# Two-layer adaLN transformer: the opening's stacks, weight loads and row maxima in another order

### Which function is being tuned?

```python
mod = (_silu(L0_c) @ L0_wmod).reshape(L0_c.shape[0], 6, 1, -1)
sa, ca, ga, sb, cb, gb = ...                       # shifts, scales and gates of each batch
ga = (2 * (ga >= 0) - 1) * jnp.maximum(jnp.abs(ga), 0.25)
h = _layernorm(x) * (1 + ca) + sa
x = x + ga * attention(h)                          # causal, ALiBi, 16 heads of 16
h = _layernorm(x) * (1 + cb) + sb
x = x + gb * ffn(h)                                # silu(gate) * up, 1024 hidden
```

### Which lines change?

- All four stacks are issued one after another; the FFN weights go out after the gates, ahead of the x of batches 1 to 3.
- The rows of the modulations move to PSUM banks 2 to 6, and the first group's 32 units use banks 0 and 1 alone: 4 units, then 4 after each of the six products of the second modulation, then 4. The modulation rows are turned after the maxima.
- 11 units of the second group run before the first `km_scores`, and 3 instead of 4 between those of heads 1 to 7.
- ScalarE's high parts of the FFN weights move to head 8, GpSimd's low parts behind the second layer norm; the rows of the second group's maxima go out before the zero fill.

```diff
+FIRST_UNITS = 4
+EARLY_UNITS = 11
...
-            n, at = ((4, 0), (6, 1024))[layer]
+            n, at = ((4, 1024), (6, 2048))[layer]
...
-            stack(0, 0, 2)
-            sp.dma_start(wgate, chunks(wgate_d)).then_inc(s["in_ffn"], 16)
-            sp.dma_start(wup, chunks(wup_d)).then_inc(s["in_ffn"], 16)
-            sp.dma_start(wdown, chunks(wdown_d)).then_inc(s["in_ffn"], 16)
-            stack(0, 2, 4)
+            stack(0, 0, 4)
...
                 .then_inc(s["gates_in"], 16)
+            sp.dma_start(wgate, chunks(wgate_d)).then_inc(s["in_ffn"], 16)
+            sp.dma_start(wup, chunks(wup_d)).then_inc(s["in_ffn"], 16)
+            sp.dma_start(wdown, chunks(wdown_d)).then_inc(s["in_ffn"], 16)
             for b in range(1, B):
...
             sp.wait_ge(s["pre_pool"], 4)
+            max_rows(0, 1)
             for j in range(SLOTS):
                 sp.dma_start(rows_d[j * P:(j + 1) * P, :], zero_rows).then_inc(s["zfill"], 16)
-            max_rows(0, 1)
...
             third_max_part(0, 0)
+            pool.wait_ge(s["gates_in"], 32)
+            residual_bias(0, NT)
+            third_max_part(0, 1)
+            ln_pool(1)
             for i, (raw, high, low) in enumerate(w0_pieces):
                 pool.wait_ge(s["w_high"], i + 1)
                 gp.tensor_tensor(low, raw, high, ALU.subtract).then_inc(s["w_low"], 1)
-            pool.wait_ge(s["gates_in"], 32)
-            residual_bias(0, NT)
-            third_max_part(0, 1)
...
                     if first and h == HG:
                         max_parts(b, 1, 7)
+                        act.wait_ge(s["in_ffn"], 48)
+                        act.wait_ge(s["rows_kept"], 64)
+                        for raw, high, low in w0_pieces:
+                            ac.copy(high, raw).then_inc(s["w_high"], 1)
...
-            act.wait_ge(s["in_ffn"], 48)
-            for raw, high, low in w0_pieces:
-                ac.copy(high, raw).then_inc(s["w_high"], 1)
             max_parts(0, 0, 0)
...
+            head_maxima(0, 0, (0, 1), 0, FIRST_UNITS)
             dve.wait_ge(s["in_wo0"], 32)
             gate_rows(0)
...
+            head_maxima(0, 0, (0, 1), FIRST_UNITS, FIRST_UNITS + 24)
             gate_rows(1)
+            head_maxima(0, 0, (0, 1), FIRST_UNITS + 24, 32)
+            max_resid(0, 0, 0)
             dve.wait_ge(s["modT_ps"], 2)
             mod_out(0, 6)
             mod_out(1, 0)
-            head_maxima(0, 0, (0, 1, 4, 5), 0, 32)
-            max_resid(0, 0, 0)
...
-                for bank in ((0, 1), (2, 3, 4))[layer]:
+                for i, bank in enumerate(((2, 3), (4, 5, 6))[layer]):
                     for c in range(KE):
                         last = mm(ps[0:B, bank, :], scT[:, layer, c, :], wmod[layer][:, c, first:first + 512],
                                   start=(c == 0), stop=(c == KE - 1))
+                        if between is not None:
+                            between(KE * i + c)
...
+                    max_units(b, 1, (6, 7), 0, EARLY_UNITS)
                     km_scores(0)
-                    pe.wait_ge(s["a_vc"], 2 * b + 2)
-                    max_units(b, 1, (6, 7), 0, 4)
                     for h in range(1, HG):
-                        km_scores(h, lambda i, h=h: max_units(b, 1, (6, 7), 4 * h + i, 4 * h + i + 1))
+                        u = EARLY_UNITS + 3 * (h - 1)
+                        km_scores(h, lambda i, u=u: max_units(b, 1, (6, 7), u + min(i, 3), u + min(i + 1, 3)))
...
-            pe.wait_ge(s["a_h"], KE)
+            pe.wait_ge(s["a_r1"], 2)
             mod_rows(0)
-            pe.wait_ge(s["a_r1"], 3)
-            pe.wait_ge(s["in_mod2"], 16)
-            mod_rows(1)
-            pe.wait_ge(s["rows_plain"], 4)
-            pe.wait_ge(s["a_vc"], 2)
-            turn_mod_rows()
             pe.wait_ge(s["in_const"], 16 * 6)
             pe.wait_ge(s["preset"], 3)
-            pe.wait_ge(s["rows_gate"], 3)
+            max_units(0, 0, (0, 1), 0, FIRST_UNITS)
             pe.wait_ge(s["a_r1"], 4)
-            max_units(0, 0, (0, 1, 4, 5), 0, 32)
+            pe.wait_ge(s["a_vc"], 2)
+            pe.wait_ge(s["in_mod2"], 16)
+            mod_rows(1, lambda i: max_units(0, 0, (0, 1), FIRST_UNITS + 4 * i, FIRST_UNITS + 4 * i + 4))
+            max_units(0, 0, (0, 1), FIRST_UNITS + 24, 32)
             turn_max(0, 0, 0)
-            pe.wait_ge(s["a_r1"], 4)
+            pe.wait_ge(s["rows_plain"], 4)
+            turn_mod_rows()
             pe.wait_ge(s["modT_done"], 6)
```

More of the change, by code:

```diff
@@ L494, in _ @@
                 gp.tensor_tensor(low, raw, high, ALU.subtract).then_inc(s["w_low"], 1)
-            pool.wait_ge(s["gates_in"], 32)
-            residual_bias(0, NT)
-            third_max_part(0, 1)
             with pool.Fori(0, B - 1) as b:
-                ln_pool(2 * b + 1)
                 residual_bias(b + 1, NT * (2 * b + 2))
@@ L503, in _ @@
                 third_max_part(b + 1, 1)
-            ln_pool(2 * B - 1)
+                ln_pool(2 * b + 3)
             ln_pool(2 * B)
@@ L1386, in mod_columns, with mod_rows @@
                 last.then_inc(s["modT_ps"], 1)
-            def mod_rows(layer):
+            def mod_rows(layer, between=None):
                 first = (2 * E, 0)[layer]
-                for bank in ((0, 1), (2, 3, 4))[layer]:
+                for i, bank in enumerate(((2, 3), (4, 5, 6))[layer]):
                     for c in range(KE):
```

### What did one profiled run look like?

One profiled execution on the slowest core, in us unless ns is written; L12 is line 12 of the kernel. 1 busy time (PEld: TensorE's weight loads), 2 busy tenths in 40 slices (PEclk: granted clock), 3 DMA queues, 4 the chain that ended last, 5 costly groups with the idle time before them and its releaser, 6 DMA issues.

```text
span 1069.2 us, 16254 instructions
## 1 busy us (share of the span) xinstructions
PE 981.7 (92%) x5744; PEld 669.7 (63%) x5745; DVE 546.8 (51%) x1422; ACT 374.1 (35%) x673; POOL 229.1 (21%) x200
## 2 busy tenths in 40 slices
PE   6778999999999996999889989989999999999996
PEld 4245565556555653788777777867777655565664
DVE  2663665366536644264745664574565454233433
ACT  2245313531453153334634543453464121111110
POOL 4042100110011000013203301420330006345552
PEclk9879999999999999899999999999999999999998
DMA  8980900180028001220000000000030762422220
GB/s 222 207 238 12 109 1 3 21 98 1 1 27 91 2 2 56 102 89 1 2 1 1 20 0 0 0 20 0 0 138 2 261 230 79 114 65 81 74 67 11
DMA packets 49338, 65.42 MB, mean 61 GB/s; under 512 B 11117, under 2 KB 41716, under 8 KB 48774
## 3 DMA queue, kind: packets, MB, share of 16 engines
q1 hardware_dynamic: 45212, 56.38, 22.6%
q0 software_dynamic: 4080, 8.42, 2.6%
HBM read 42.88 MB, written 11.87 MB: 51 GB/s over the span
## 4 chain that ended last, share of the span: by engine, by line
PE 77%; DVE 9%; ACT 6%; issue 5%; DMA 1%; POOL 0%; DVEq 0%; SPq 0%; POOLq 0%; ACTq 0%
PE ps L1360 14%; PE ps L1691 10%; PE ps L1373 8%; PE ps L1868 7%; PE ps L1786 5%; PE ps L1885 4%; PE ps L1460 3%; PE ps L1440 3%; PE ps L1485 3%; PE ps L1674 2%; PE ps L1751 2%; PE ps L1418 2%; PE ps L1704 2%; PE ps L1333 2%; ACT arena L733 2%
## 5 line engine op out<-in xcount | busy, mean ns | idle before, releaser
L945 DVE TENSOR_REDUCE arena<-ps 128x1 f32<-128x512 f32 (+3 forms) x256 | 120.3, 489 | 64.2 <-PE ps L1442 62.7
L1691 PE MATMUL ps<-arena_parts,gates_bc_parts 128*128 128x512 f32 x384 | 108.6, 405 | 4.3 <-DVE arena L1105 3.8
L528 POOL TENSOR_TENSOR rnorm<-ssq,minus_half 128x8 f32<-128x8 f32 x32 | 52.7, 1647 | 257.8 <-DVE ssq L1098 257.8
L642 ACT ACTIVATE arena<-ps 128x1280 f32<-128x1280 f32 x64 | 77.6, 1235 | 75.5 <-PE ps L1487 75.1
L1360 PE MATMUL ps<-arena_parts,gates_bc_parts 128*128 128x512 f32 x256 | 86.9, 430 | 2.2 <-ACT arena_parts L592 1.9
L1440 PE MATMUL ps<-arena 99*128 99x512 bf16 (+3 forms) x256 | 80.4, 326 | 6.6 <-DVE arena L945 5.7
L1691 PEld LDWEIGHTS ps<-arena_parts,gates_bc_parts 128*128 128x128 f32 x384 | 69.3, 188 | 23.1 <-DVE arena L1105 9.3
L1868 PE MATMUL ps<-arena,gates_bc 128*128 x184 | 82.9, 593 | 0.6 <-ACT gates_bc L801 0.6
L1373 PE MATMUL ps<-WA,arena 128*128 128x256 f32 x256 | 73.5, 397 | 0.0
L852 DVE SCALAR_TENSOR_TENSOR utmp<-ps,gates_bc 128x256 f32<-128x256 f32 x64 | 26.9, 420 | 89.3 <-PE ps L1786 57.1
L1485 PE MATMUL ps<-arena 102*128 102x512 bf16 (+3 forms) x256 | 60.9, 307 | 11.1 <-ACT arena L642 5.8
(11 more groups left out here) (213 smaller groups left out, 1932.6 us busy)
## 6 DMA issues: line engine op xcount, KB each, us to landing
arena<-arena SPq DMA_DIRECT2D x96, 128.0 KB, 6.1
arena<-in_gu SPq DMA_DIRECT2D x8, 1024.0 KB, 13.9
WA<-in_dn SPq DMA_DIRECT2D x8, 512.0 KB, 12.9
routed_rows<-arena SPq DMA_DIRECT2D x23, 129.0 KB, 5.1
gates_bc<-routed_rows SPq DMA_DIRECT2D x23, 129.0 KB, 2.0
x_all<-in_x SPq DMA_DIRECT2D x4, 512.0 KB, 8.5
arena<-in_wkv SPq DMA_DIRECT2D x1, 2048.0 KB, 9.6
gates_bc<-mod_rows_kept SPq DMA_DIRECT2D x1, 2048.0 KB
```

Source lines behind the costliest of these rows:

```text
L528: gp.tensor_tensor(rnorm[:, u % 2, :], ssq[:, u % 2, :], minus_half[:, :], ALU.pow)\
L642: ac.activation(probs[:, h % 8, :], banks(3 * (h % 2), 3)[:, 0:KM], ACT.Exp, scale=float(D0) ** -0.5).then_inc(s["a_exp"], 1)
L945: v.reduce_max(rowmax[:, h:h + 1, qt], ps[:, banks_of[u % len(banks_of)], 0:(qt + 1) * P], AX_X)\
L1691: last = mm(ps[:, bank + half, :], h[:, c, t * P:(t + 1) * P], w[:, c, col + half * 512:col + half * 512 + 512], start=(i == 0), stop=(i = ...
```

### How fast was the old version?

| what | value |
|---|---|
| time, median of 3 runs (lowest to highest) | 1071.38 us (1070.12 to 1074.27) |
| profiled execution, its own time | 1071.05 us |
| its span in the trace | 1069.2 us |
| TensorE matmul busy | 981.7 us (92%) |
| VectorE, ScalarE, GpSimd busy | 546.8, 374.1, 229.1 us |
| row maxima L945, 256 of them | 120.3 us busy, 489 ns each |
| longest TensorE wait after the first 10 us of the opening (L1485, on a transfer) | 5.3 us |

### Faster or slower?

New time over old: 1.0091, so slower.

The changed kernel takes 1081.32 us (median of 4 runs, 1081.20 to 1082.16) against 1071.85 beside it: the ratio is 1.0091, with a 95% interval of 1.0079 to 1.0103, so it is slower by about 9.5 us. The profiled execution took 1081.2 us with a span of 1079.3. The kernel before was run again beside each set of experiments, with a median of 1070.94 beside the first four and 1071.37 beside the last two, so differences of less than about 1 us between sets are not read.

A forecast was written before the change was run, and what follows sets the result against it. No single engine was taken as the limit, but the opening's chain of transfers, VectorE row maxima and TensorE products. About 3 us of waiting for x, less 1 us given back, made 2 us slower: 1073 us, range 1066 to 1080.

The forecast's parts named there:

- The first units start near 34 us, some 4 sooner.: Opening: first maxima wait only for the first two stacks, so the first unit starts near 34 us, some 4 us sooner.
- Thirty-two maxima at 0.52 us, 3 us of gate rows, 2 of modulation products, 1 of low clock: First group on two banks: maxima 16.6 us plus 3, 2 and 1 make 23, ending at 57 us against 51.3.
- The eleven early units leave 21: Second group: eleven units fill the rows' travel, 21 remain for the heads, and it ends near 77 us, as before.
- The x behind the weights lands near 81 us: Transfer queue: 3 MB of FFN weights, 8 to 9 us, precede later batches' x; VectorE and context products stand about 3 us.
- A shorter second group may give back 1 us: End of the opening: the second group, with fewer units left among the heads, may return 1 us.
- The rival gain, 1067 us: Opening: modulation products hide wholly and 11 early units save their full 5.7 us, giving 1067 us; chance of faster 0.20.
- the sum that let the second group end near 77 as before: Second group: 32 maxima at 0.52 us plus about 3 us of turns and modulation columns, ending near 77 us.
- The forecast's way to a real loss: Opening: first group runs at the low clock and x lands past 84 us, giving 1079 us; chance of slower 0.23.

### Why was the prediction wrong?

The forecast was 1073 us, no real change, within 1066 to 1080. The measured time is 1081.32 us, slower by 9.5.

**The main cause** is the new arrangement of the first group's row maxima: two PSUM banks instead of four, the modulation products among the units, the gate rows between the maxima. (A unit is one score block on TensorE and its row maximum on VectorE; a group has 32.) With this part alone undone the changed kernel took 1072.17 us, 9.15 less; with this part alone made in the old kernel it took 1080.09 us, 9.15 more than before. The group's maxima went from 12.8 us, first to last, to 23.9. The gate rows' share (3.1 us) is read from the trace and was not run by itself.

Point by point:

- *The first units start near 34 us, some 4 sooner.* Too early. They started at 36.56, only 1.2 us sooner than before. The step took the end of the stacks from the rate of a window of 4 us. In windows of half a microsecond the old kernel's queue still moved 123 and 147 GB/s from 34 to 35 us and rose to 410 behind that, and the changed kernel issued its stacks 0.6 us later (21.08 against 20.46). That explains 1.6 of the 2.6 us; the rest is open.
- *Thirty-two maxima at 0.52 us, 3 us of gate rows, 2 of modulation products, 1 of low clock: 23 us, and the first group ends at 57.* It ended at 61.3: 2.6 us of that are the late start, 1.7 are this sum, which came to 24.7. The pace of 0.52 held inside a step (2.07 us for four), and the gate rows cost the 3 us that were forecast. The term that failed is the products, put at 2 us. Each holds TensorE for 0.96 us with the next unit behind it. Five of the six leave VectorE idle for 0.77 us, 3.9 in all; the sixth lies under gate rows. What the forecast also missed is where the products had stood: TensorE waited 6.6 us for the stacks in the changed kernel, a wait that the products had filled. With them ahead of the units again, still on two banks, the first unit started at 36.53 us, the group took 20.9 us instead of 23.9, and the kernel 1076.98 us, 4.3 less by the medians. In the profiled executions the first FFN began 4.9 us sooner, 1.6 of it because the context product described below kept its clock. A third bank gave 3.3 more by the medians, to 1073.69, but only 0.8 at the first FFN of the profiled executions, so its share is not settled.
- *The eleven early units leave 21, and the second group ends 20 us later near 77, as before.* It ended at 83.85. The filling works: from one turn of maxima to the next it takes 22.6 us against 26.0. But the forecast counted on 20. Its 32 maxima took 20.0 us (63.84 to 83.80) instead of 16.6. The granted clock was 0.50 from 60 to 72 us, the first eleven units took 2.28 us a four, and then VectorE stood 2.16 us until the next unit came, behind the scores of the first heads. How much of this the clock alone makes was not separated. With the first group put back the same 32 maxima also took 20 us, so this miss does not hang on the first group's arrangement.
- *The x behind the weights lands near 81 us, and VectorE stands 3 us.* The mechanism was right, its size off. The x landed at 86, most of that because the whole stretch was late, and VectorE waited 1.1 us. What was not forecast, and put at nothing, is the second blow: the second context product (attention weights times values), which is behind that wait, ran at the low clock, 3.98 us instead of 2.36. With x ahead of the weights the kernel took 1078.66 us, 2.7 less by the medians; in the traces the product ended 3.0 us sooner, 1.4 from its start and 1.6 from its clock.
- *A shorter second group may give back 1 us.* Nothing came back: from the start of the statistics of x to the second context product it took 2.96 us against 2.95.
- *The rival gain, 1067 us, if the products hide wholly and the early units save all they can.* The products were not hidden. But the early units and the stacks do save that much: with the first group as before and x ahead of the weights the kernel took 1066.83 us, 4.5 under the old one. With only the first group put back this gain was eaten by a wait for x of 2.6 us and a context product of 4.50 us instead of 2.36.

Added up, the forecast had the statistics of x start some 3 us later than before and 1 us given back. They started 8.0 us later (86.20 against 78.20), nothing was given back, and the low clock of the context product added 1.6: the 9.6 us that the first FFN begins late.

The failing step was the sum that let the second group end near 77 as before: its start came 2.6 us late, the first group's products cost 3.9 us instead of 2, and the second group's maxima 20.0 instead of 16.6. The forecast's way to a real loss, a first group at the low clock and x past 84, had the late x right (86), but the first group ran at the full clock from 42 to 58 us and was late for the other reasons. The range was too narrow for a sum of five terms on one chain.

The Trainium skill says in "Trainium Kernel Development and Optimization", section Best Practices, that consistent bubbles can be a sign that SBUF or PSUM has run out. The trace agrees for part of it: with the products ahead of the units, a third bank took four maxima from 2.28 us to 1.93. The regular gap of 0.77 us, however, went with the products while the banks were still two.

The Trainium skill, "TensorE: Matmul & The Clock Gate", section "A second HAM failure mode: psum-queue depth-cycling", says that short idle times between groups of matmuls that cycle through PSUM banks can send the clock back and forth. The traces agree in part: with the products ahead of the units and three banks the granted clock stayed at 0.50, the level of 1.2 GHz, from 42 to 60 us and did not go back and forth. With two banks and the products among the units, where TensorE was idle 0.62 us in every four units, it was 1.00 from 42 to 58.

### What carries over to other kernels?

Independent work is hidden on an engine that runs in order only if it fits into a wait that is there anyway. Here the change took six modulation products (5.15 us of the 8.75 in a row) out of a wait of 6.6 us for the stacks and put them among units that two buffers pace, where each product of about 1 us starved the engine behind it for 0.77. Before work moves, look at what it covered where it stood, and count the buffers of the stretch that it goes to: four maxima took 1.60 us on four banks and 2.07 to 2.28 on two. And where a bulk load moves later, ask what is queued behind it: here 3 MB ahead of x ate a gain of 4.5 us.

### What did the runs show of the hardware?

- The same product cost more behind a longer wait of TensorE. The second context product took 2.36 us behind waits of 1.2 and 1.5 us, and of 2.38 with the products ahead on two banks. It took 3.95 behind one of 2.57 (products ahead, three banks), 3.98 behind one of 2.73 and 4.50 behind one of 4.25. The granted clock was 0.66 in the stretches of the 3.95 (84 to 89 us) and of the 3.98 (89 to 94), and 0.50 in that of the 4.50 (80 to 84). Each is one execution.
- The modulation products among the units cost a gap each, but with them the granted clock was 1.00 from 42 to 58 us; with them ahead of the units it was 0.50, on two banks from 42 to 70 and on three from 42 to 60. What that gave back of the saving was not measured by itself.
- The stacks, 128 KB each into 16 partitions, ran at 119 to 124 GB/s at a transfer share of 1.17 to 1.19; in 72 to 80 us, when weights and x came in, the changed kernel had 391 GB/s.
- Loads ahead in the queue held SyncE, which issues: three issues of x took 9.43 us behind the weights and 1.73 without them. With x ahead of the weights its issues took 1.80 us, and the next load behind the weights took 6.54 to issue.
